# Scan preparation in three blocks of 128 partitions

### What is the reference?

```python
def _selective_scan(xp, dt, A, Bm, Cm):
    def step(h, inp):
        x_t, dt_t, B_t, C_t = inp
        dA = jnp.exp(dt_t[..., None] * A)
        h = dA * h + (dt_t * x_t)[..., None] * B_t[:, None, :]
        y_t = jnp.einsum('bdn,bn->bd', h, C_t)
        return (h, y_t)
    ...
xz = x @ W_in                                # 192 -> 2 * 384
xp, z = jnp.split(xz, 2, axis=-1)
Bm, Cm = jnp.split(xp @ W_x, 2, axis=-1)     # 64 states each
dt = jax.nn.softplus(xp @ W_dt + b_dt)       # 384 -> 384
A = -jnp.exp(A_log)
y = _selective_scan(xp, dt, A, Bm, Cm) + xp * D
y = y * jax.nn.silu(z)
return y @ W_out
```

### What does the change do?

The preparation holds the channels on 128 partitions in KB = 3 blocks: the weights, the bias (loaded to b_dt), x, dt and its parts. The projections of x, dt, B and C, the softplus chain, the parts and the stores run over three blocks instead of four. The gating and the output projection keep blocks of 96, so x is also copied to yT in blocks of 96 by six DMAs, from which ScalarE takes x * D. The last quarter of each half's channels is stored for the x spread by two DMAs per image instead of one. l (softplus, then dt * x) has a buffer of its own and no longer shares that of silu, so the copies of z no longer wait for the stores. The x projection waits for w_in alone, the rest for the other weights. GpSimd's first product waits until all parts of the second half are there, and the gates begin at step 56 (image 7) instead of image 6. In other functions the block count and the piece order change in the same way (ORDER goes away).

```diff
-    ORDER = (0, 2, 1, 3)
     XR = 64
+    KB = DI // 128
     BY_DMA = STEPS - 2
-    XC = BY_DMA * GRP - P
+    XC = BY_DMA * GRP
+    NXC = DI // 2 - XC
     NX = 2 * (STEPS - BY_DMA)
-    Z_FROM, GATES_FROM = 2, 6
+    Z_FROM, GATES_FROM = 2, 7 * STEPS
     SILU_AT = (6 * STEPS + 2, 10 * STEPS + 2)
-    bc_d = nc.dram_tensor("bc_rows", [B, ROWS, P, T], BF16).ap()
-    x_d = nc.dram_tensor("x_rows", [B, KI, P, T], F32).ap()
-    xr_d = nc.dram_tensor("x_part_rows", [B, 6, P - XC, T], BF16).ap()
+    bc_d = nc.dram_tensor("bc_rows", [B, 3 * DI, T], BF16).ap()
+    x_d = nc.dram_tensor("x_rows", [B, DI, T], F32).ap()
+    xr_d = nc.dram_tensor("x_part_rows", [B, 6, NXC, T], BF16).ap()
...
-        parts = sb("parts", [P, 3, KI, TOK], BF16)
-        x_parts = sb("x_parts", [P, 3, 2, TOK], BF16)
+        parts = sb("parts", [128, 3, KB, TOK], BF16)
+        x_parts = sb("x_parts", [128, 3, 2, TOK], BF16)
+        l = sb("l", [128, KB, TOK])
+        b_dt = sb("b_dt", [128, KB])
...
-        w_dt = within_states(0, 0, KI, DI)
-        w_b = within_states(0, KI * DI, KI, 2, NS)
-        w_c = within_states(0, KI * (DI + 2 * NS), KI, 2, NS)
-        v, e, xp = (within_states(1, i * KI * TOK, KI, TOK) for i in range(3))
+        w_dt = within_states(0, 0, KB, DI)
+        w_b = within_states(0, KB * DI, KB, 2, NS)
+        w_c = within_states(0, KB * (DI + 2 * NS), KB, 2, NS)
+        v, e, xp = (within_states(1, i * KB * TOK, KB, TOK) for i in range(3))
         dt = e
-        l = silu
         dtx = l
...
-                def store_x(p, i):
-                    m = ORDER[i]
-                    n = XC if m % 2 else P
-                    sp.wait_ge(s_dtc, dt_chain(DTX, KI * p + i + 1))
-                    sp.dma_start(x_d[HB * p:HB * (p + 1), m, 0:n, :].rearrange("b p t -> p b t"),
-                                 dtx[0:n, m, HT * p:HT * (p + 1)].rearrange("p (b t) -> p b t", t=T)).then_inc(s_xw[i // 2], 16)
+                sp.dma_start(w_out[:, :, :], A["L0_attn_W_out"].rearrange("(k p) d -> p k d", p=P)).then_inc(s_y96, 16)
+
+                def store_x(p, m):
+                    n = 128 if m < KB - 1 else DI // 2 + XC - 128 * m
+                    sp.wait_ge(s_dtc, dt_chain(DTX, KB * p + m + 1))
+                    sp.dma_start(x_d[HB * p:HB * (p + 1), 128 * m:128 * m + n, :].rearrange("b p t -> p b t"),
+                                 dtx[0:n, m, HT * p:HT * (p + 1)].rearrange("p (b t) -> p b t", t=T)).then_inc(s_xw[m // 2], 16)
+
+                def x_stored(half, last):
+                    sp.wait_ge(s_xw[0], 32 * (half + 1))
+                    if last:
+                        sp.wait_ge(s_xw[1], 16 * (half + 1))
 
                 def store_rows(b):
-                    sp.wait_ge(s_lo, KI * (b // HB + 1))
-                    sp.dma_start(bc_d[b].rearrange("r p t -> p r t"),
+                    sp.wait_ge(s_lo, KB * (b // HB + 1))
+                    sp.dma_start(bc_d[b].rearrange("(x p) t -> p x t", p=128),
                                  parts[:, :, :, b * T:(b + 1) * T].rearrange("p i k t -> p (i k) t")
                                  ).then_inc(s_wr[b % 2], 16)
 
                 def store_x_rows(b):
                     sp.wait_ge(s_xs, LO * (b // HB + 1))
-                    sp.dma_start(xr_d[b].rearrange("r p t -> p r t"),
-                                 x_parts[XC:P, :, :, b * T:(b + 1) * T].rearrange("p i u t -> p (i u) t")
-                                 ).then_inc(s_wr[b % 2], 16)
+                    for u in range(2):
+                        at = u * DI // 2 + XC - 128 * (u + 1)
+                        sp.dma_start(xr_d[b].rearrange("(i u) p t -> u p i t", u=2)[u],
+                                     x_parts[at:at + NXC, :, u, b * T:(b + 1) * T]).then_inc(s_wr[b % 2], 16)
+
+                def blocks_of_96(first, last):
+                    at = first
+                    while at < last:
+                        n = min(P - at % P, 128 - at % 128)
+                        sp.dma_start(yT[at % P:at % P + n, at // P, 0:TOK],
+                                     xp[at % 128:at % 128 + n, at // 128, :]).then_inc(s_y96, 16)
+                        at += n
 
                 def load_rows(b):
...
-                for i in range(KI - 1):
-                    store_x(0, i)
-                sp.wait_ge(s_xw[0], 32)
+                sp.wait_ge(s_xp, KB)
+                sp.wait_ge(s_xpa, KB)
+                blocks_of_96(0, DI)
+                for m in range(KB):
+                    store_x(0, m)
+                x_stored(0, False)
                 load_x(0, 0)
-                store_x(0, KI - 1)
                 store_rows(0)
+                x_stored(0, True)
                 load_x(0, 1)
                 sp.wait_ge(s_wr[0], 16)
                 load_rows(0)
-                sp.wait_ge(s_xw[1], 32)
                 load_x(0, 2)
                 store_x_rows(0)
                 store_rows(1)
                 store_x_rows(1)
-                sp.wait_ge(s_wr[0], 32)
+                sp.wait_ge(s_wr[0], 48)
                 load_x_rows(0)
-                sp.wait_ge(s_wr[1], 32)
+                sp.wait_ge(s_wr[1], 48)
                 load_rows(1)
                 load_x_rows(1)
                 store_rows(2)
...
                 def project_dt(p, i):
                     a, b = HALVES[p]
-                    m = ORDER[i]
-                    for k in range(KI):
-                        mm = pe.matmul(half_bank(i, p)[0:P], w_dt[:, k, m * P:(m + 1) * P], xp[:, k, a:b],
-                                       start=(k == 0), stop=(k == KI - 1))
+                    m = i
+                    for k in range(KB):
+                        mm = pe.matmul(half_bank(i, p), w_dt[:, k, m * 128:(m + 1) * 128], xp[:, k, a:b],
+                                       start=(k == 0), stop=(k == KB - 1))
...
-                pe.wait_ge(s_w, 8 * 16)
+                pe.wait_ge(s_win, 16)
                 pe.wait_ge(L["out"], L["base"] + 2)
                 for p in range(2):
-                    for m in range(KI):
+                    for m in range(KB):
                         project_x(p, m)
-                pe.wait_ge(s_xp, KI)
-                for i in range(KI):
+                pe.wait_ge(s_w, 10 * 16)
+                pe.wait_ge(s_xp, KB)
+                for i in range(KB):
                     project_dt(0, i)
-                pe.wait_ge(s_xpa, KI)
-                for i in range(KI):
+                pe.wait_ge(s_xpa, KB)
+                for i in range(KB):
                     project_dt(1, i)
                 for p in range(2):
                     for which in range(2):
                         project_bc(p, which)
                 pe.wait_ge(s_bc, 4)
-                pe.wait_ge(s_v, 2 * KI)
+                pe.wait_ge(s_v, 2 * KB)
...
-                    for i in range(2):
-                        act.wait_ge(s_xw[i], 32 * (p + 1))
-                    act.wait_ge(s_xs, LO * (p + 1))
...
-                    act.mul(yT[:, m, 0:TOK], xp[:, m, :], V[0:P, ROW_D + m:ROW_D + m + 1]).then_inc(s_xpa, 1)
-
-                for m in range(KI):
+                    act.wait_ge(s_y96, 7 * 16)
+                    act.mul(yT[:, m, 0:TOK], yT[:, m, 0:TOK], V[0:P, ROW_D + m:ROW_D + m + 1]).then_inc(s_xpa, 1)
...
                 x_rest(0, R1)
                 x_rest(0, LO)
+                pool.wait_ge(s_lo, 2 * KB)
                 gated = 0
...
-                    if b >= GATES_FROM and c in (1, 5) and gated <= min(b - 2, HB - 1 if b < SILU_AT[1] // STEPS + 1 else B):
+                    if n >= GATES_FROM and c in (1, 5) and gated <= min(b - 2, HB - 1 if b < SILU_AT[1] // STEPS + 1 else B):
...
-                    dve.wait_ge(s_pj, PDT + KI * p + i + 1)
-                    dve.tensor_scalar(v[:, m, a:b], half_bank(i, p)[0:P], V[:, ROW_BDT + m:ROW_BDT + m + 1], None,
+                    (a, b), m = HALVES[p], i
+                    dve.wait_ge(s_pj, PDT + KB * p + i + 1)
+                    dve.tensor_scalar(v[:, m, a:b], half_bank(i, p), b_dt[:, m:m + 1], None,
                                       ALU.add).then_inc(s_v, 1)
```

More of the change, by code:

```diff
@@ L507, in build_scan_block @@
         L = dict(g["norm"], base=LN_SCAN)
-        PX, PDT, PBC, PZ = 0, 2 * KI, 4 * KI, 4 * KI + 4
+        PX, PDT, PBC, PZ = 0, 2 * KB, 4 * KB, 4 * KB + 4
         ABS, EXP, ONE = range(1, 4)
@@ L552, in _ @@
             def _(sp):
-                sp.dma_start(w_in[:, :, :], A["L0_attn_W_in"].rearrange("(k p) d -> p k d", p=P)).then_inc(s_w, 16)
-                sp.dma_start(w_dt, A["L0_attn_W_dt"].rearrange("(k p) d -> p k d", p=P)).then_inc(s_w, 16)
-                wx = A["L0_attn_W_x"].rearrange("(k p) d -> p k d", p=P)
+                sp.dma_start(w_in[:, :, :], A["L0_attn_W_in"].rearrange("(k p) d -> p k d", p=P)).then_inc(s_win, 16)
+                sp.dma_start(w_dt, A["L0_attn_W_dt"].rearrange("(k p) d -> p k d", p=128)).then_inc(s_w, 16)
+                for m in range(KB):
```

(64 more changed lines are left out.)

31 lines of the change are left out of this document (15 added, 16 removed).

### Where does the old version spend its time?

One profiled execution on the slowest core, in us unless ns is written; L12 is line 12 of the kernel. 1 busy time (PEld: TensorE's weight loads), 2 busy tenths in 40 slices (PEclk: granted clock), 3 DMA queues, 4 the chain that ended last, 5 costly groups with the idle time before them and its releaser, 6 DMA issues. The chain is left out here.

```text
span 768.5 us, 13151 instructions
## 1 busy us (share of the span) xinstructions
PE 582.9 (76%) x5107; PEld 420.9 (55%) x5107; DVE 484.8 (63%) x618; ACT 380.3 (49%) x614; POOL 415.2 (54%) x318
## 2 busy tenths in 40 slices
PE   1959625768576656676727899999998988579997
PEld 1636402223222222233427889999984765379995
DVE  5242789999799989999357574444212361557442
ACT  1234967677766676665245324444401454463440
POOL 1030069999799999999264415555504020254550
PEclk9959956566757756687758689999995898669997
DMA  7040559998969979883360023320000000222300
GB/s 157 2 99 0 97 105 213 194 200 180 187 147 192 188 156 191 179 190 80 82 176 1 0 72 89 91 70 0 0 1 1 1 3 3 73 57 74 87 0 25
DMA packets 62650, 70.39 MB, mean 92 GB/s; under 512 B 38424, under 2 KB 53828, under 8 KB 62596
## 3 DMA queue, kind: packets, MB, share of 16 engines
q1 hardware_dynamic: 61520, 68.97, 41.1%
q10 hardware_dynamic: 1076, 0.68, 0.4%
HBM read 66.79 MB, written 2.84 MB: 91 GB/s over the span
## 5 line engine op out<-in xcount | busy, mean ns | idle before, releaser
L1084 DVE TENSOR_TENSOR_SCAN hs<-PS,xs 128x888 f32<-128x888 f32 x128 | 245.7, 1984 | 10.9 <-POOL xs L979 6.9
L979 POOL TENSOR_TENSOR xs<-xs,bb 128x888 f32<-128x888 f32 x128 | 241.6, 1925 | 5.3 <-DMA xs<-x_rows 5.3
L1561 POOL TENSOR_TENSOR moe_hid_lo<-moe_hid,moe_hid_hi 128x592 fp32r<-128x592 f32 x72 | 109.3, 1542 | 120.5 <-ACT moe_hid_hi L1733 120.2
L901 ACT ACTIVATE PS<-PS,a_neg 128x864 f32<-128x864 f32 x128 | 123.6, 967 | 41.9 <-PE PS L684 41.5
L684 PE MATMUL PS<-rows_bc,sel 12*128 12x444 bf16 x256 | 60.2, 471 | 81.9 <-DVE hs L1084 70.5
L1739 ACT ACTIVATE moe_hid<-PS,VB 128x592 f32<-128x592 f32 x72 | 54.5, 756 | 115.9 <-PE PS L1606 107.1
L1606 PE MATMUL PS<-moe_x_hi,moe_w_hi 128*128 128x296 f32 x288 | 88.7, 318 | 18.9 <-issue 17.3
L1623 PE MATMUL PS<-moe_w_hi,moe_hid_hi 128*128 128x192 f32 (+1 forms) x360 | 100.8, 280 | 0.9 <-DVE moe_gT L1848 0.9
L1623 PE MATMUL PS<-moe_w_lo,moe_hid_hi 128*128 128x192 f32 (+1 forms) x360 | 100.6, 279 | 0.0
L1623 PE MATMUL PS<-moe_w_hi,moe_hid_lo 128*128 128x192 f32 (+1 forms) x360 | 100.4, 279 | 0.0
L709 PE MATMUL PS<-hs,c_diag 128*32 128x192 f32 x1184 | 95.2, 455 | 0.0
(11 more groups left out here) (257 smaller groups left out, 887.3 us busy)
## 6 DMA issues: line engine op xcount, KB each, us to landing
xs<-x_rows SPq DMA_DIRECT2D x96, 444.0 KB, 6.6
moe_w<-in_L_ffn_w SPq DMA_DIRECT2D x8, 576.0 KB, 5.6
moe_w<-in_L_ffn_w SPq DMA_DIRECT2D x8, 384.0 KB, 3.4
moe_w<-in_L_ffn_w SPq DMA_DIRECT2D x16, 192.0 KB, 4.0
moe_w<-in_L_ffn_W SPq DMA_DIRECT2D x8, 288.0 KB, 3.1
img<-in_x SPq DMA_DIRECT2D x3, 576.0 KB, 7.2
moe_w<-in_L_ffn_W SPq DMA_DIRECT2D x8, 192.0 KB, 2.4
moe_w<-in_L_ffn_W SPq DMA_DIRECT2D x16, 96.0 KB, 2.5
```

The costliest lines, as they stand in the source:

```text
L901: act.activation(d, d, ACT.Exp, scale=a_neg[:, 0:1]).then_inc(s_da, 1)
L979: pool.tensor_tensor(x, x, bb[:, b % 2, :].unsqueeze(1).to_broadcast([128, GRP, T]), ALU.mult).then_inc(s_u, 1)
L1084: dve.tensor_tensor_scan(hs[:, b % 2, :, :, c].rearrange("p f t -> p (f t)"), decay_ps(n), xs[:, c, :], 0.0, ALU.mult, ALU.add).then_inc(s ...
L1561: pool.tensor_tensor(hid_p[s][1][:, m, :], hid[(s * MC + m) % 3][:, :], hid_p[s][0][:, m, :].bitcast(F32), ALU.subtract).then_inc(s_hlo, 1)
```

### How long did it take before?

| | before |
|---|---|
| median of 3 runs | 767.12 us |
| the profiled execution's own time | 770.42 us |
| its span in the profile | 768.5 us |
| granted TensorE clock, mean | 0.788 |
| TensorE matmuls busy | 582.9 us (76%) |
| VectorE busy | 484.8 us (63%) |
| GpSimd busy | 415.2 us (54%) |
| ScalarE busy | 380.3 us (49%) |
| scans, L1084, 128 of 128x888 | 245.7 us, 1984 ns each, 10.9 us idle before them |
| products, L979, 128 of 128x888 | 241.6 us, 1925 ns each, 5.3 us idle before them |

### Did it help?

The kernel now needs 1.5% less time.

The kernel takes 760.14 us after the change (median of 20 runs, 748.16 to 763.14), beside 767.19 us before (median of 20 runs, 757.05 to 771.72). The ratio of the runs is 0.9851 with a 95% interval of 0.9803 to 0.9900, and the medians lie 0.9% apart: the kernel is about 1 to 1.5% faster. The ratio counts only runs within 1.5% of their kernel's fastest, 6 of the 20 after, and the medians count all, which is why the two differ. The profiled execution took 757.87 us, with a span of 756.1.

What follows compares the result with a forecast made beforehand. VectorE's scans set the pace after a dependent preparation chain; starting 14 us earlier (10 from fewer pieces, 4 from held products), with lost lead and gates cancelling, nets about 14 of 767: 753 us, range 746 to 761.

Steps and rivals of the forecast that it cites:

- Start 14 us earlier: Preparation before the first scan: a quarter fewer pieces save 10 us and holding GpSimd's products about 4.0, so scans start 14 earlier.
- the fourth piece that goes away: Preparation, first projection to first scan: three blocks instead of four take 10 us off 53.
- the subtraction that GpSimd's products had stretched to 4.47 us: VectorE subtraction at 96.56 in the preparation: siblings take 0.45 us, so holding GpSimd's early products returns about 4.0.
- a 128-partition operation costs what a 96-partition one did: Elementwise operations of the preparation: elements per partition set the cost, so wider blocks cost no more each.
- the dt projection: TensorE in the preparation: 64 matmuls in 16.11 us become 36, about 9.1 us.
- the x projection: TensorE in the preparation: 32 matmuls become 24, 10.71 us falling to about 8.
- The 7 us of slack: Rows spread at 100.76, before the first scan: they do not hold the start back, but leave only some 7 us.
- The gates: Scan at 210.19 waited 5.03 us for GpSimd, held by a gate wanting SiLU; later gates return some 2.2 us.
- GpSimd loses its lead: Start of the scans: without two early products, GpSimd's two x rests, 1.3 us each, delay the scans by about 2.
- The two cancel: Whole kernel: about 2 us from GpSimd's lost lead against some 2.2 from the gates, leaving net about 14 of 767.
- The rival that the prediction named: All 16 images: GpSimd runs late, scans wait about 1 us in each, ending at 769; no separate chance given.

### Why was the prediction right on the whole and wrong in one term?

**The main cause.** The kernel is faster because the preparation of the scan, a serial chain ahead of everything, has three pieces per half instead of four: from the first x projection to the first scan it takes 39.9 us in place of 53.0. With the three blocks alone, with GpSimd's first products not held back until all parts of dt are there and the gates as before, it took 41.1 us, and that kernel measured 0.990 of the time before (0.984 to 0.9959); the whole change measures 0.985 (0.980 to 0.990). Most of the shorter preparation is given back at once: at the 16th scan, the last of image 1, 3.7 of the 13.1 us are left. Another 2.9 us come from the later gates, read from one trace. The held products add nothing that was measured: alone in the kernel before they gave 1.0003 (0.9948 to 1.0057).

**Start 14 us earlier: nearly right in sum, by a split that was off.** The prediction took 10 us for the fourth piece that goes away and 4 for the subtraction that GpSimd's products had stretched to 4.47 us. The first scan follows the first projection 13.1 us sooner. That a 128-partition operation costs what a 96-partition one did held (0.45 us each), and the dt projection fell from 16.1 to 9.1 us as forecast; the x projection took 8.9, not 8. But the blocks alone gave 11.9 us with the products not held, and the hold's share is not shown: it completes the parts of dt 3.1 us sooner, after which the first scan waits for the rows' round trip through memory. Four kernels with this preparation, products held, took 39.9 to 41.4 us to the first scan, the one with the products free 41.1. The 7 us of slack that the prediction saw at the rows were used up, so its two savings do not add up; that their sum came out near is in part luck.

**The gates: right, somewhat small.** Forecast 2.2 us, measured 2.9 with the gates alone moved: the wait of 5.03 us becomes 2.85, and some small waits for GpSimd (0.3 us each) are fewer as well.

**"GpSimd loses its lead, which delays the scans by about 2": this is the step that failed.** The scans of images 0 and 1 wait 9.4 us where they waited 0.6, and the lead is not what is behind most of it. With the three blocks and no hold, so with the lead of two products kept, they still waited 8.5 us. Holding the products mattered by itself only in the kernel before: there the waits rose from 0.6 to 4.4 us.

What the prediction lacked is the start-up of the DMA traffic. With the row stores of two images left out and the second half's x stores moved to images 4 to 6, image 1's waits fell from 7.6 to 0.6 us and its last scan came 5.0 us earlier. The first four loads of image 1 landed 6.8 us after their issue in the middle instead of 9.4 (13.1 at worst), and the third pair no longer stood in the queue behind two stores that took 4.6 us to issue. Issuing the three pairs of loads 5.1, 1.5 and 4.3 us earlier, with all stores kept, only moved the wait to the third (5.7 us).

Why the same kinds of stores did no harm before the change is argued, not tested. There image 1's first load went out 3.9 us after the first scan, the others at 3.8 us intervals, and they landed in 7.4 us in the middle, though the engines were full from 115 us on (share 1.05). Now the first load goes out 10.4 us after the first scan, because the queue waits for the next rows' round trip while the engines stand at a share of 0.05, and then loads and stores go out in a bunch that fills them (1.06, 212 GB/s). Image 0's waits, 1.8 of the 9.4 us, end with ScalarE's decays and stayed when the stores were taken away; their cause is open.

**"The two cancel", so 14 of 767 net: too large for that reason.** The prediction set 2 us of lost lead against 2.2 from the gates; measured are 8.8 against 2.9. 13.1 earlier, 8.8 given back in images 0 and 1, 2.9 from the gates and 0.3 of small differences are 7.5 us, and 0.7 for the first projection that waits for its own weights alone makes 8.2. That lies between the medians' 7.1 and the ratio's 11.4 us (1.5% of 767; its interval is 7.7 to 15). The measured 760.14 us lies just under the upper end of the predicted range, 761: by the medians the gain is half of the forecast 14. The rival that the prediction named, one more store per image making GpSimd late in each of 16 images, did not happen: from image 2 to image 5 VectorE scans 8 steps in 15.28 us and never waits, as before. It was the right resource, and it bit only while the start-up's stores were under way.

### What carries over to other kernels?

When a serial preamble gets shorter, price what the steady stage needs in its first rounds: here 8.8 of 13.1 us came back as waits, and taking stores away from around the second round's loads brought its last scan 5.0 us forward. Read the issuing queue too, and not only the share of the DMA engines: here the queue stood behind a round trip while the engines were idle (share 0.05), and a few microseconds later loads and stores together filled them. And issuing loads sooner didn't help once the engines were full; taking other traffic out of the way did. Before adding two savings, look whether something else ends right behind the first: here the rows' round trip hid the second.

### What did the runs show of the hardware?

Beside GpSimd's products, VectorE operations with both inputs in SBUF were held up, and the scans, with one input in PSUM, were not. A VectorE subtraction or product with both inputs in SBUF takes 0.46 us alone, and 4.47 us beside two of GpSimd's products (3.78 us), or 2.06 beside one, whereas the scans, whose decay lies in PSUM, keep 1985 ns beside an unbroken row of products. The Trainium skill, SBUF — State Buffer, section "Who interferes with whom", says that a VectorE instruction with two SBUF inputs contends with a GpSimd instruction that reads SBUF, and that one with at most one SBUF input, outside the 2-port perf modes, does not; the traces agree. What I had not expected is that removing this block is worth nothing: it was 4 us of the chain, and in the kernel before the held products lost them again before image 2.

The issue of a DMA can itself take long. A pair of stores of 10.4 KB each kept the sync engine's queue for 4.60 us as the DMA engines filled, where such a pair took 1.06 us earlier in the same trace; everything behind it in the queue waits as well. With the loads issued first, a pair of x loads took 4.81 us. What sets it is not shown: other issues with the engines full took their usual time (a pair of x loads 1.09 us at 111.91). The Trainium skill, DMA: Bandwidth & Descriptors, section "Specifications", puts the least transfer size for line rate at 512 bytes. These rows are 37 bfloat16 values, so 74 bytes, and the profile of the kernel after counts 39,944 of 64,554 packets under 512; that the stores' short packets are what fills the engines is argued, as no run here varied the packet's size.
